# Attention 1 of a two-layer network: its first pair of heads projected straight into operand rows, with the other projections moved in among the score tiles

### Which function is being tuned?

```python
def _L1_attn_ref(x, Wq, Wk, Wv, Wo):
    N_HEAD = 16
    N_KV_HEAD = 4
    ...
    Q = (x @ Wq).reshape(B, T, h, k).transpose(0, 2, 1, 3)
    K = (x @ Wk).reshape(B, T, g, k).transpose(0, 2, 1, 3)
    V = (x @ Wv).reshape(B, T, g, k).transpose(0, 2, 1, 3)
    K = jnp.repeat(K, h // g, axis=1)
    V = jnp.repeat(V, h // g, axis=1)
    ...
    Q = Q * cos + rotate_half(Q) * sin
    K = K * cos + rotate_half(K) * sin
    scores = jnp.einsum('bhqk,bhsk->bhqs', Q, K) / jnp.sqrt(jnp.float32(k))
    causal = jnp.tril(jnp.ones((T, T), dtype=bool))
    scores = jnp.where(causal[None, None], scores, -jnp.inf)
    A = jax.nn.softmax(scores, axis=-1)
    Y = jnp.einsum('bhqs,bhsk->bhqk', A, V)
    Y = Y.transpose(0, 2, 1, 3).reshape(B, T, D)
    return Y @ Wo
```

### What does the change do?

The first pair of heads no longer goes through DRAM for its first 512 positions. Weights with each column repeated for the operand rows of the pair are made by GpSimd in feed-forward 0, four products (24 matmuls of 512 columns) give the pair's queries and keys in that layout, and VectorE turns them there with a table in the same layout. The query units come ahead of the key unit. Only the first two of the six units are projected ahead of attention; the other four and the values stand behind places 0, 1, 3 and 4 of the ring. The 15 matmuls without use are gone. The loads of the other operands stand behind the first unit's maxima and, for the second half of the queries, behind those of units 3 and 4 instead of unit 2. Units 0 to 8 have their tiles spaced by 0.75 step where it was 1 for some. In attention 0, value products 4 to 7 stood behind place 8 of the ring, and stand behind places 9 and 10.

```diff
+    wr1_hi, wr1_lo = (sb(f"wr1_{i}", [P, 2, 2, NC, P], F32R, I_ + 4 * K * j) for j, i in enumerate(("hi", "lo")))
+    low_rows1 = sb("low_rows1", [P, 2, HALF], F32R, I_ + 8 * K)
+    rope_rows = sb("rope_rows", [P, 2, HALF], F32, H_ + 44 * K)
...
-        VALUES = {6: (0, 1), 7: (2, 3), 8: (4, 5, 6, 7)}
+        VALUES = {6: (0, 1), 7: (2, 3), 9: (4, 5), 10: (6, 7)}
...
-                  head=None):
+                  head=None, dense=0):
...
-            due[i] = later = min(tstart[u] - ahead(u), later - (1 if ahead(u) == lead else 0.75))
+            due[i] = later = min(tstart[u] - ahead(u), later - (1 if ahead(u) == lead and u >= dense else 0.75))
...
+                            if head and v == 0:
+                                head.gpsimd(pool)
                             loads(pool, v)
                             extra_pool(pool, v)
...
+                if 28 <= k < 34:
+                    pair1_weights(pool, k - 28)
...
+    def pair1_weights(pool, n):
+
+        if n == 0:
+            pool.wait_ge(s_a1, len(a1_chunks))
+            pool.memset(wr1_hi[:].bitcast(F32), 0.0).then_inc(s_wr1, 1)
+            return
+        if n == 1:
+            pool.memset(wr1_lo[:].bitcast(F32), 0.0).then_inc(s_wr1, 1)
+            return
+        op, low = divmod(n - 2, 2)
+        w = ((w1q_hi, w1q_lo), (w1k_hi, w1k_lo))[op][low]
+        pool.wait_ge(s_wr1, 2 * n - 2)
+        rows = w[:].rearrange("p e c (r x) -> p (e c) r x", r=2 if op == 0 else 4)[:, :, 0:2, 0:HD]
+        dst = (wr1_lo if low else wr1_hi)[:, op, :, :, :].rearrange("p e c (r d s) -> p (e c) r d s", r=2, s=SLOTS + 1)
+        for r in range(2):
+            pool.tensor_copy(dst[:, :, r, :, 0:SLOTS], rows[:, :, r, :].bitcast(F32).unsqueeze(3).broadcast_to([P, 2 * NC, HD, SLOTS]))\
+                .then_inc(s_wr1, 1)
...
+        pool.dma_start(rope_rows[:], a["rope_rows"]).then_inc(s_rope, 16)
+        pool.dma_start(rep1[:], a["rep1"]).then_inc(s_rope, 16)
...
-    units1 = [("k", 0, 0), ("q", 0, 0), ("q", 1, 0), ("k", 0, 1), ("q", 0, 1), ("q", 1, 1)]
+    units1 = [("q", 0, 0), ("q", 1, 0), ("k", 0, 0), ("k", 0, 1), ("q", 0, 1), ("q", 1, 1)]
...
-    items1 = [("k", 0, 4, 0), ("q", 0, 2, 0), ("q", 2, 8, 0), ("k", 0, 4, 1), ("q", 0, 8, 1)]
+    items1 = [("q", 1, 3, 0), ("q", 3, 8, 0), ("k", 0, 4, 0), ("k", 0, 4, 1), ("q", 0, 8, 1)]
...
-    LOAD1_AT = {-1: (2,), 2: (3, 4)}
+    LOAD1_AT = {0: (1, 2), 3: (3,), 4: (4,)}
...
+        if u == 0:
+            pe.wait_ge(s_pair1, len(straight0) + 2)
         for n, (op, p0, p1, hf) in enumerate(items1):
-            if u == p0 + 8 * hf:
+            if u == (p0 + 8 * hf if op == "q" else 4 + 4 * hf):
                 pe.wait_ge(s_in1[n], 32)
...
+    def job_free(pe, n):
+        if n >= 2:
+            pe.wait_ge(s_sin, n - 1)
+        else:
+            pe.wait_ge(s_pair1f, 3 * n + 2)
+    def pair1_product(pe, n):
+        op = 1 - n
+        for r in range(2):
+            mm = product(pe, PS[:, 4 + 2 * n + r, :], lambda c: wr1_hi[:, op, r, c, :], lambda c: wr1_lo[:, op, r, c, :],
+                         lambda c: xhi[:, c, 0:HALF], lambda c: xlo[:, c, 0:HALF], NC)
+        mm.then_inc(s_pair1p, 1)
+    def unit1_product(pe, n):
+        op, m, hf = units1[n]
+        pe.wait_ge(pre1.features.lo, pre1.features.base + 2 * hf + 2)
+        job_free(pe, n)
+        h = slice(HALF * hf, HALF * hf + HALF)
+        for r in range(2):
+            if op == "q":
+                hi, lo = (lambda c: w1q_hi[:, r, c, P * m:P * m + P]), (lambda c: w1q_lo[:, r, c, P * m:P * m + P])
+            else:
+                hi, lo = (lambda c: w1k_hi[:, r, c, :]), (lambda c: w1k_lo[:, r, c, :])
+            mm = product(pe, PS[:, 4 + 2 * (n % 2) + r, :], hi, lo, lambda c: xhi[:, c, h], lambda c: xlo[:, c, h], NC)
+        mm.then_inc(s_qk1, 1)
+    def values1_product(pe):
+        pe.wait_ge(s_sin, len(units1) - 1)
+        for n in range(NT):
+            t = slice(P * n, P * n + P)
+            mm = product(pe, PS[:, 4, 64 * n:64 * n + 64], lambda c: xhi[:, c, t], lambda c: xlo[:, c, t],
+                         lambda c: w1v_hi[:, c, :], lambda c: w1v_lo[:, c, :], NC)
+        mm.then_inc(s_v1, 1)
+    def pair1_rows(dve, n):
+        op = 1 - n
+        dve.wait_ge(s_pair1p, len(straight0) + n + 1)
+        for r in range(2):
+            dve.tensor_tensor(rot[:, n, r, :], PS[:, 4 + 2 * n + r, :], rope_rows[:, r, :], ALU.mult).then_inc(s_pair1f, 1)
+        dve.wait_ge(s_pair1f, 3 * n + 2)
+        dve.tensor_tensor(qf[:, n, :], rot[:, n, 0, :], rot[:, n, 1, :], ALU.add).then_inc(s_pair1f, 1)
+    def pair1_low(dve, n):
+        op = 1 - n
+        dve.wait_ge(s_pair1h, len(straight0) + n + 1)
+        dve.scalar_tensor_tensor((q1_t, k1_t)[op][:, 0, 0:HALF], qf[:, n, :], rep1[:, 1, op:op + 1],
+                                 low_rows1[:, n, :].bitcast(F32), ALU.add, ALU.subtract).then_inc(s_pair1, 1)
+    def unit1_turn(dve, n):
+        op, m, hf = units1[n]
+        dve.wait_ge(s_qk1, n + 1)
+        if n >= 2:
+            dve.wait_ge(s_qf1, n - 1)
+        else:
+            dve.wait_ge(s_pair1f, 3 * n + 3)
+        h = slice(HALF * hf, HALF * hf + HALF)
+        dve.tensor_tensor(rot[:, n % 2, 0, :], PS[:, 4 + 2 * (n % 2), :], rope[:, 0, h], ALU.mult).then_inc(s_cos, 1)
+        dve.tensor_tensor(rot[:, n % 2, 1, :], PS[:, 5 + 2 * (n % 2), :], rope[:, 1, h], ALU.mult).then_inc(s_sin, 1)
+    def unit1_low(dve, n):
+        op, m, hf = units1[n]
+        part = parts1[part_of[op, m]]
+        dve.wait_ge(s_qk1h, n + 1)
+        dve.tensor_tensor(part[:, 1, HALF * hf:HALF * hf + HALF], qf[:, n % 2, :],
+                          part[:, 0, HALF * hf:HALF * hf + HALF].bitcast(F32), ALU.subtract).then_inc(s_qk1l, 1)
+    def values1_keep(dve):
+        dve.wait_ge(s_v1, 1)
+        dve.wait_ge(s_a1c, 1)
+        dve.tensor_copy(vaug[:, :, 0:GROUPS * VW].rearrange("p t (h w) -> p t h w", w=VW)[:, :, :, 0:HD],
+                        PS[:, 4, :].rearrange("p (t h w) -> p t h w", t=NT, w=HD)).then_inc(s_vaug1, 1)
+    def unit1_sum(pool, n):
+        pool.wait_ge(s_sin, n + 1)
+        if n >= 2:
+            pool.wait_ge(s_qk1l, n - 1)
+        else:
+            pool.wait_ge(s_pair1, len(straight0) + n + 1)
+        pool.tensor_tensor(qf[:, n % 2, :], rot[:, n % 2, 0, :], rot[:, n % 2, 1, :], ALU.add).then_inc(s_qf1, 1)
+    def unit1_hi(act, n):
+        op, m, hf = units1[n]
+        act.wait_ge(s_qf1, n + 1)
+        act.activation(parts1[part_of[op, m]][:, 0, HALF * hf:HALF * hf + HALF], qf[:, n % 2, :], ACT.Copy)\
+           .then_inc(s_qk1h, 1)
+    class Head1:
+        UNITS = {0: 2, 1: 3, 3: 4, 4: 5}
+        VALUES_AT = 4
+        @staticmethod
+        def tensor(pe, n):
+            if n == 0:
+                pe.wait_ge(pre1.features.lo, pre1.features.base + 4)
+            if n in Head1.UNITS:
+                unit1_product(pe, Head1.UNITS[n])
+            if n == Head1.VALUES_AT:
+                values1_product(pe)
+        @staticmethod
+        def vector(dve, n):
+            if n in Head1.UNITS:
+                unit1_turn(dve, Head1.UNITS[n])
+                unit1_low(dve, Head1.UNITS[n] - 1)
+            if n == Head1.VALUES_AT:
+                unit1_low(dve, len(units1) - 1)
+                values1_keep(dve)
+        @staticmethod
+        def scalar(act, upto):
+            if upto:
+                for n in range(FIRST_UNITS + 2):
+                    unit1_hi(act, n)
+            else:
+                for n in range(FIRST_UNITS + 2, len(units1)):
+                    unit1_hi(act, n)
+        @staticmethod
+        def gpsimd(pool):
+            load1(pool, 0)
+            for n in range(FIRST_UNITS + 2, len(units1)):
+                unit1_sum(pool, n)
 
...
             pe.wait_ge(s_a1, len(a1_chunks))
...
+            pe.wait_ge(s_wr1, 10)
+            pe.wait_ge(pre1.features.lo, pre1.features.base + 2)
+            for n in range(2):
+                pair1_product(pe, n)
+            for n in range(FIRST_UNITS):
+                unit1_product(pe, n)
 
         @staticmethod
         def scalar(act):
...
+            act.wait_ge(s_rope, 48)
+            for n in range(2):
+                op = 1 - n
+                act.wait_ge(s_pair1f, 3 * n + 3)
+                act.activation(low_rows1[:, n, :], qf[:, n, :], ACT.Copy, scale=rep1[:, 0, op:op + 1]).then_inc(s_pair1h, 1)
+            Head1.scalar(act, True)
 
         @staticmethod
         def gpsimd(pool):
             pool.wait_ge(post_f0.x, NT)
             pool.memset(vaug[:], 1.0).then_inc(s_a1c, 1)
...
+            for n in range(FIRST_UNITS + 2):
+                unit1_sum(pool, n)
 
         @staticmethod
         def vector(dve):
...
+            dve.wait_ge(s_rope, 48)
+            pair1_rows(dve, 0)
+            pair1_rows(dve, 1)
+            pair1_low(dve, 0)
+            pair1_low(dve, 1)
+            unit1_turn(dve, 0)
+            unit1_turn(dve, 1)
+            unit1_low(dve, 0)
 
...
```

(27 more changed lines are left out.)

### What does the profiler show before the change?

One profiled execution on the slowest core, in us unless ns is written; L12 is line 12 of the kernel. 1 busy time (PEld: TensorE's weight loads), 2 busy tenths in 40 slices (PEclk: granted clock), 3 DMA queues, 4 the chain that ended last, 5 costly groups with the idle time before them and its releaser, 6 DMA issues.

```text
span 911.6 us, 14136 instructions
## 1 busy us (share of the span) xinstructions
PE 849.7 (93%) x5208; PEld 554.9 (61%) x5208; DVE 584.2 (64%) x877; ACT 468.6 (51%) x911; POOL 361.6 (40%) x452
## 2 busy tenths in 40 slices
PE   7988999999889999998899999989999999999994
PEld 5643333333567677776744444367788888888883
DVE  5868999994376777766566777436445454454544
ACT  3356888888566546542135666755333333333323
POOL 4121214420024554434435355412446555655632
PEclk9989999999999999999859999999999999999997
DMA  8599230200002000000984100000431011010001
GB/s 244 120 194 183 51 89 5 72 1 3 1 1 96 1 1 0 1 1 18 219 161 110 41 3 2 2 2 1 177 125 68 3 70 69 1 70 1 1 0 47
DMA packets 22905, 51.37 MB, mean 56 GB/s; under 512 B 5516, under 2 KB 9804, under 8 KB 21556
## 3 DMA queue, kind: packets, MB, share of 16 engines
q0 software_dynamic: 10784, 30.49, 13.6%
q1 hardware_dynamic: 11908, 19.91, 7.7%
q10 hardware_dynamic: 144, 0.07, 0.0%
HBM read 39.47 MB, written 13.07 MB: 58 GB/s over the span
## 4 chain that ended last, share of the span: by engine, by line
PE 69%; DVE 16%; ACT 6%; issue 5%; POOL 2%; DMA 1%; SPq 0%; ACTq 0%; DVEq 0%; POOLq 0%
PE PS L589 39%; PE PS L970 10%; PE PS L952 9%; DVE mx L1051 6%; PE PS L921 5%; ACT pt L1015 2%; DVE stats L340 2%; DVE f_g L1462 1%; PE PS L940 1%; PE PS L926 1%; ACT g_hi L1370 1%; DMA wraw<-in_w_attn 1%; PE PS L933 1%; DVE x_res L396 1%; PE PS L1258 1%
## 5 line engine op out<-in xcount | busy, mean ns | idle before, releaser
L1051 DVE TENSOR_REDUCE mx<-PS 128x2 f32<-128x1024 f32 (+1 forms) x224 | 246.3, 1109 | 37.7 <-PE PS L921 17.2
L1015 ACT ACTIVATE pt<-PS 128x512 f32<-128x512 f32 x448 | 222.9, 550 | 87.0 <-PE PS L952 86.9
L1984 DVE TENSOR_TENSOR m_glo<-m_g,m_ghi 128x512 fp32r<-128x512 f32 x64 | 89.0, 1391 | 125.5 <-ACT m_ghi L1960 125.5
L970 PE MATMUL PS<-pt,vaug 128*32 128x256 f32 (+1 forms) x1664 | 141.5, 390 | 1.8 <-ACT o_t L1026 0.9
L2004 POOL TENSOR_TENSOR m_sw<-m_s,wb 128x512 f32<-128x512 f32 x64 | 82.8, 1294 | 132.4 <-ACT m_s L1815 111.3
L1815 ACT ACTIVATE m_s<-PS 128x512 f32<-128x512 f32 x64 | 38.1, 597 | 161.8 <-PE PS L589 161.8
L952 PE MATMUL PS<-q_t,k_t 64*128 64x512 f32 x448 | 108.6, 480 | 5.6 <-ACT pt L1015 4.7
L952 PEld LDWEIGHTS PS<-q_t,k_t 64*128 64x128 f32 x448 | 43.1, 187 | 99.4 <-ACT pt L1015 81.2
L921 PE MATMUL PS<-k_t,q_t 64*128 64x512 f32 (+1 forms) x448 | 94.7, 421 | 6.9 <-DVE mx L1051 6.5
L589 PE MATMUL PS<-xhi,w_hi 128*128 128x512 f32 x256 | 100.6, 393 | 0.1
L589 PE MATMUL PS<-xlo,w_hi 128*128 128x512 f32 x256 | 100.2, 392 | 0.0
(11 more groups left out here) (253 smaller groups left out, 1476.7 us busy)
## 6 DMA issues: line engine op xcount, KB each, us to landing
stage<-in_w_f POOLq DMA_DIRECT2D x7, 1536.0 KB, 7.1
q_t<-scr_q POOLq DMA_DIRECT2D x16, 256.0 KB, 4.9
wb<-scr_w SPq DMA_DIRECT2D x7, 512.0 KB, 7.3
k_t<-scr_k POOLq DMA_DIRECT2D x6, 512.0 KB, 6.1
stage<-in_w_f POOLq DMA_DIRECT2D x6, 512.0 KB, 3.9
scr_k<-parts SPq DMA_DIRECT2D x8, 256.0 KB, 3.4
scr_q<-parts SPq DMA_DIRECT2D x16, 128.0 KB, 2.6
q_t<-scr_q POOLq DMA_DIRECT2D x2, 1024.0 KB, 10.9
```

What stands on the lines that cost most here:

```text
L970: m = pe.matmul(PS[32 * j:32 * j + 32, 7, lo - 256 * half:256], vaug[:, kt, w:w + 32], pt[:, s % 4, par, lo:hi], start=kt == 0, stop=s + 1 ...
L1015: act.activation(pt[:, s % 4, par, q0:HALF], PS[:, 4 + (2 * s + par) % 3, q0:HALF], ACT.Exp, scale=0.25).then_inc(s_e, 1)
L1051: dve.tensor_reduce(mx[:, u % 4, qt:qt + 5:4, kh], PS[:, 2 * (n % 2):2 * (n % 2) + 2, 0:w], AX.X, ALU.max).then_inc(s_max, 1)
L1984: dve.tensor_tensor(m_glo[:, k % 3, :], m_g[:, k % 2, :], m_ghi[:, k % 3, :].bitcast(F32), ALU.subtract)\
```

### How long did it take before?

| what | before |
|---|---|
| device time, median of 3 runs | 908.77 us (907.99 to 908.85) |
| profiled execution: own time | 913.33 us |
| profiled execution: span | 911.6 us |
| TensorE busy, whole span | 849.7 us (93%) |
| VectorE busy, whole span | 584.2 us (64%) |
| ScalarE busy, whole span | 468.6 us (51%) |
| GpSimd busy, whole span | 361.6 us (40%) |
| mean granted clock of TensorE | 0.968 |
| TensorE's share of the chain that ended last | 69% |

### What was expected?

The prediction took TensorE to bound the kernel around the change. It summed 6 + 5 - 3 + 1.3 to about 9.5 us saved, so 899.3 us, range 892 to 906, with chance 0.87 of faster.

### Faster or slower?

Slower: a run takes 1.7% more time than it did.

The changed kernel took 925.32 us, median of 4 runs (923.25 to 926.36), beside 908.81 us of the kernel before (907.99 to 909.75): a ratio of 1.0169, 95% interval 1.015 to 1.0187. It is slower by 16.5 us by these medians (15.4 us by the ratio), where 899.3 us was predicted.

The account below looks back on a forecast made before the run.

Parts of the forecast that it names:

- TensorE's work stays level: Around the projection of attention 1: 24 added matmuls, about 5 us, are offset by removing 5.11 us of filler.
- The first transposed scores 9 us earlier: Start of attention 1: with the new projection order they come near 454 us instead of 463.38 us.
- Five tiles come back at 0.6 us each: Attention 1: five fewer tiles made ahead cost 0.6 us each later, leaving 6 us net of the 9 us gain.
- The clock stays up over the seam, 5 us: Projection into attention 1: if TensorE stays busy, roughly 10 us of half-clock steps from 463 to 473 us shrink by about 5 us.
- The late load, 3 us: Second half of queries, loaded behind unit 4 about five steps before unit 8's first tile: TensorE may stand for 3 us.
- Attention 0, 1.3 us: Two value products of 0.71 us plus their bias matmul no longer hold up the next maxima, gaining about 1.3 us.
- GpSimd's copies in feed-forward 0 off the path: Feed-forward 0: GpSimd's extra copies are off the path; no time was put on them.
- The way to the other side: Clock falls already in the projection, stays down past 473 us, and the late load stalls: about 914 us; slower had chance 0.07.

### Why was the prediction wrong?

**The main cause.** The kernel became slower by two parts of its schedule, not by the projection that gave the change its name. First, the score tiles of attention 1's units 0, 6, 7 and 8 were spaced by 0.75 step of the loop and not by 1, as those of units 1 to 5 already were, so that 9 tiles stood ahead of the first transposed scores, not 14, and the others were pressed into the steps behind. Put alone into the kernel before, this made it slower by a ratio of 1.0094 (1.0059 to 1.0129), and the stretch from the first projection matmul of attention 1 to the end of its first eight units took 106.2 us in place of 99.3. Second, the second half of the queries was loaded too late: TensorE stood for 5.17 us, and with the load alone moved back to where it had been the kernel's ratio to before fell from 1.0169 to 1.0076, the stretch from 113.6 to 105.9 us. With both undone the stretch took 99.8 us, so that 7.7 and 6.1 us account for 13.8 of the 14.2 us (99.34 to 113.58) by which it had grown. In the times a ratio of 1.0049 remained with both undone, which is taken up below.

**TensorE's work stays level: right.** 24 more matmuls and 15 fewer of filler left it busy for 853.0 us, before 849.7.

**The first transposed scores 9 us earlier: right in sign, half in size.** They came 38.0 us after the projection's start and not 42.9. But this was the spacing's doing: with the old spacing and the early load they came at 44.0 us, although the first pair still went straight to its rows. The sign was right by the five tiles left for later, not by the new order. The projection in the new order then gained nothing by itself: 99.8 us for the stretch beside 99.3.

**Five tiles come back at 0.6 us each: the step that failed.** They were priced as TensorE's own time, 3 us, and that part came: in units 2 to 5, at full clock and with the load moved back, TensorE was busy for 25.1 us with the new spacing and 22.1 us with the old. What it had put at nothing is the rest. TensorE also stood 2.4 us longer there: the maximum of a tile of 1024 columns takes VectorE 1.24 us, the ring has two slots, and a score tile of 0.33 to 0.44 us waits for the maximum that frees the slot two places back. And the half-level clock ended 64.6 us after the first projection matmul and not 54.2 (in the kernel before, the spacing alone moved this from 54.5 to 64.7), so that unit 1 took 9.9 us and not 7.1. The five tiles thus cost not 3 us but about 12: all of the 5.9 us by which the first transposed scores came sooner, and 6.1 us more. With the load in its old place, the kernel with the new spacing was 2.2 us ahead of that with the old at the end of unit 0 (55.46 against 57.62 us), and 6.1 us behind at the end of unit 5 (93.92 against 87.81). Why the spacing makes the low clock last longer is not shown.

**The clock stays up over the seam, 5 us: wrong.** It fell to its half level at about 447.3 us, 30 us after the projection began, within the products for the values. In 455 to 467 us it was at 0.50 as before, and TensorE was less busy, since it waited for maxima and their split. The prediction took the 15 matmuls without use for plain cost. In the kernel before the clock also fell behind the value products, at about 444.2 us, but it came back to 1.00 at about 447.6 us while those matmuls ran, and fell again only at about 454.4 us. With the load and the spacing undone, half level lasted about 24 us from the value products on, as it did before, so the new order of projection gained nothing in clock. Seven matmuls of 512 columns between the value products did not keep it up, and the stretch grew by 3.4 us (99.77 to 103.13).

**The late load, 3 us: the mechanism was right, the size was not.** The load was issued from 487.00 us, wanted 8.2 us later, and landed 13.3 us after the issue, not 10.9. The stand alone was 5.17 us, and then 12 us ran at half level, which was not counted: with the load moved back the stretch was 7.7 us shorter. With the stand filled by matmuls without use the clock stayed at 1.00 there and 3.1 of the 8.1 us that the load cost behind unit 2 came back. The Trainium skill, page "TensorE: Matmul & The Clock Gate", section "HAM oscillation — how this bites in real kernels", tells of the same pattern: a wait for a DMA between two bursts of matmuls lets the next burst start at half speed. This case's trace agrees: 0.50 from 500 to 512 us, right behind the stand.

**Attention 0, 1.3 us: not to be measured.** That line alone, in the kernel before, gave a ratio of 1.0000 (0.998 to 1.002). The lead of 2.1 us that the changed kernel's trace showed in attention 0 is thus not in the times; the profiled execution of before had half-level clock there (0.51 in 55 to 60 us) and was itself 4.5 us over its median.

**GpSimd's copies in feed-forward 0 off the path: right as far as the traces show.** From 250 to 420 us TensorE was busy 155.9 us, before 156.4, while GpSimd went from 74.5 to 79.0 us.

**The way to the other side** named an earlier fall of the clock together with the late load, at 914 us. Both came, and the clock stayed at half level past 473 us, to about 481. Not in it were the price of the tiles pressed into the loop and the half level behind the late load's stand. The prediction's four terms, 6 + 5 - 3 + 1.3, add up to 9.3 us and not 9.5, which changes nothing here.

**What stays open.** With load and spacing undone the ratio to before is still 1.0049 (1.0009 to 1.0089), while the one trace of that kernel shows the stretch only 0.4 us longer. Its ten times fall into two groups: four took 908.78 to 912.01 us at a mean granted clock of 0.975 to 0.977, and six took 917.92 to 923.93 us at 0.957 to 0.963. The one trace is of the first group, at 912.01 us. So what remains goes with a lower clock in six of ten executions; where in the kernel it is lower, and why, is not known. Nor is it known why the clock falls at the value products.

### What carries over to other kernels?

Work that is moved later in a loop is to be priced on both engines that share it, and by the slots between them: here tiles pressed into the loop at more than one a step cost TensorE's own time, the standing for VectorE, which took 1.24 us for a tile, and a longer stretch of low clock. A load is to be placed by its time from issue to landing against the time to its first use, in steps of their measured length, and a stand of TensorE can count for more than its length: here 12 us at half level followed one of 5.17 us. And when a change has several parts, each number in its schedule deserves a run of its own: here one argument of the schedule cost about as much as the misplaced load.

### What did the runs show of the hardware?

The clock fell and stayed at its half level while TensorE was not idle. In the changed kernel TensorE was busy 4.00 of 4 us in 444 to 448 us, where the grant fell (0.91 on the mean), after standing for no more than 0.74 us at 440. In the kernel before it fell to 0.57 on the mean in the same 4 us, also with TensorE busy for 4.00 of them. With the load moved back it was busy 15.17 of 16 us in 464 to 480 us, and the grant was 0.50 throughout. The Trainium skill, page "TensorE: Matmul & The Clock Gate", section "What's actually happening", has two levels, half and full, in its table; the traces agree, with 0.50 and 1.00 in all windows that hold no change. But its table puts the full level beside a busy engine, and here the measurement decides: a TensorE that the profile shows as 95% busy can stay at half level for 16 us.
